# Norm statistics issued behind each sequence's last addition, epsilon folded into the aggregation, four identity products, and sink attention in 14 steps

### What does this kernel compute?

```python
def _layernorm(x, axis=-1, eps=1e-05):
    m = jnp.mean(x, axis=axis, keepdims=True)
    v = jnp.var(x, axis=axis, keepdims=True)
    return (x - m) / jnp.sqrt(v + eps)
...
    def _L2_attn_ref(hidden_states, Wq, bq, Wk, bk, Wv, bv, Wo, bo, sinks):
...
        q = jnp.einsum('bqm,muh->bquh', hidden_states, Wq) + bq
        k = jnp.einsum('bkm,mvh->bkvh', hidden_states, Wk) + bk
        v = jnp.einsum('bkm,mvh->bkvh', hidden_states, Wv) + bv
        cos, sin = _cos_sin(s, hidden_states.dtype)
        q = _interleaved_rope(q, cos, sin) * SCALE
        k = _interleaved_rope(k, cos, sin) * SCALE
        k = jnp.repeat(k, groups, axis=2)
        v = jnp.repeat(v, groups, axis=2)
        scores = jnp.einsum('bquh,bkuh->buqk', q, k)
...
        sink_logits = jnp.broadcast_to(sinks[None, :, None, None], (b, H, s, 1))
        combined = jnp.concatenate([scores, sink_logits], axis=-1)
        probs = jax.nn.softmax(combined.astype(jnp.float32), axis=-1)
...
    x = x + _L2_attn_ref(_layernorm(x, axis=-1), L2_attn_Wq, L2_attn_bq, L2_attn_Wk, L2_attn_bk, L2_attn_Wv, L2_attn_bv, L2_attn_Wo, L2_attn_bo, L2_attn_sinks)
    x = x + _L2_xattn_ref(_layernorm(x, axis=-1), ctx_2048, mask_BxS2_bk0)
...
```

### Which lines change?

Norm: the state of the norm is shared by all sublayers. `statistics` takes one sequence's statistics and their aggregation directly behind that sequence's last addition in the sublayer before; a third group of statistics, set once (count 0, mean 0, a sum of squares of 256 times epsilon), goes into the aggregation, so the variance comes out with epsilon in it. GpSimd's power for the next sublayer stands at the end of its program for this one. What experts' sublayers did under the power (splitting gate weights) now stands between the two normalised sequences. `WARM` is 4 in place of 8.

Sink attention: the same products, pieces and units, ordered in 14 steps with pieces sorted so that each sequence's k and first q come first; the output bias is added to `core.x` ahead of the steps; the subtraction of the maximum is issued apart from finding it; turn and values of a unit are in one step, its output products in the next; for the last unit VectorE multiplies in two halves and copies the second turned half.

```diff
@@ -30,13 +30,14 @@
 N = B * P
 LN_EPS = 1e-5
 
-WARM = 8
+WARM = 4
 
...
-SEMS = 125
+SEMS = 119
...
@@ -181,34 +188,50 @@
         core.nc.tensor.matmul(core.bank[1][:, D:D + P], core.ident, core.ident, start=True, stop=True)
 
 
+def statistics(core, dve, k, b):
+
+    nc = core.nc
+    if k >= len(SUBLAYERS):
+        return
+    if k:
+        dve.wait_ge(core.x_done, B * (k - 1) + b + 1)
+    nc.vector.bn_stats(core.stats[:, b, 0:6], core.x[:, b, :]).then_inc(core.stats_done, 1)
+    dve.wait_ge(core.stats_done, B * k + b + 1)
+    nc.vector.bn_aggr(core.mv[:, b, :], core.stats[:, b, :]).then_inc(core.mv_done, 1)
+
+
+def powers(core, pool, k):
+
+    for b in range(B):
+        pool.wait_ge(core.mv_done, B * k + b + 1)
+        core.nc.gpsimd.tensor_tensor(core.mv[:, b, 1:2], core.mv[:, b, 1:2], core.half, ALU.pow).then_inc(core.rstd_done, 1)
+
+
 def normalise(core, s, tokens=None, before_low=None, under_power=None, warm=WARM):
 
 
-    nc = core.nc
-    mv, rstd, half, xn, stats = s["mv"], s["rstd"], s["half"], s["xn"], s["stats"]
-    stats_done, mv_done, rstd_done, xn_done, turned, features_done = (
-        s["stats_done"], s["mv_done"], s["rstd_done"], s["xn_done"], s["turned"], s["features_done"])
+    nc, index = core.nc, s["index"]
+    xn, xn_done, turned, features_done = s["xn"], s["xn_done"], s["turned"], s["features_done"]
     turned_bank = [core.bank[b][:, 0:D].rearrange("p (k t) -> p k t", k=KD) for b in range(B)]
     of_sequence = lambda a, b: a[:, :, b * P:(b + 1) * P]
 
     def vector(dve):
-        nc.vector.memset(half, -0.5)
-        dve.wait_ge(core.x_loaded, 16)
-        nc.vector.bn_stats(stats[:, 0, :], core.x[:, 0, :]).then_inc(stats_done, 1)
+        if index == 0:
+
+            nc.vector.memset(core.half, -0.5)
+            nc.vector.memset(core.stats[:, :, 6:8], 0.0)
+            nc.vector.memset(core.stats[:, :, 8:9], D * LN_EPS).then_inc(core.eps_done, 1)
+            dve.wait_ge(core.x_loaded, 16)
+            dve.wait_ge(core.eps_done, 1)
+            for b in range(B):
+                statistics(core, dve, index, b)
         for b in range(B):
-            dve.wait_ge(stats_done, b + 1)
-            nc.vector.bn_aggr(mv[:, b, :], stats[:, b, :]).then_inc(mv_done, 1)
-            if b + 1 < B:
-                nc.vector.bn_stats(stats[:, b + 1, :], core.x[:, b + 1, :]).then_inc(stats_done, 1)
-            dve.wait_ge(mv_done, b + 1)
-            nc.vector.tensor_scalar(rstd[:, b:b + 1], mv[:, b, 1:2], LN_EPS, None, ALU.add).then_inc(s["eps_done"], 1)
-        if under_power is not None:
-            under_power(dve)
-        for b in range(B):
-            dve.wait_ge(rstd_done, b + 1)
+            dve.wait_ge(core.rstd_done, B * index + b + 1)
             out = xn[:, b, :] if tokens is None else tokens[:, b, :]
-            nc.vector.tensor_scalar(out, core.x[:, b, :], mv[:, b, 0:1], rstd[:, b:b + 1],
+            nc.vector.tensor_scalar(out, core.x[:, b, :], core.mv[:, b, 0:1], core.mv[:, b, 1:2],
                                     ALU.subtract, ALU.mult).then_inc(xn_done, 1)
+            if b == 0 and under_power is not None:
+                under_power(dve)
         if before_low is not None:
             before_low(dve)
         if "xl" in s:
@@ -219,9 +242,8 @@
                                         ALU.subtract).then_inc(features_done, 1)
 
     def gpsimd(pool):
-        for b in range(B):
-            pool.wait_ge(s["eps_done"], b + 1)
-            nc.gpsimd.tensor_tensor(rstd[:, b:b + 1], rstd[:, b:b + 1], half[:, b:b + 1], ALU.pow).then_inc(rstd_done, 1)
+        if index == 0:
+            powers(core, pool, index)
 
     def tensor(pe):
         pe.wait_ge(core.const_loaded, 16)
...
@@ -1240,8 +1261,9 @@
         rest(chunks - 1)
         dve.wait_ge(y_made, 1)
         for j in range(B):
-            last = nc.vector.tensor_tensor(core.x[:, j, :], y_bank[:, j * D:(j + 1) * D], core.x[:, j, :], ALU.add)
-        last.then_inc(core.sublayer_done, 1)
+            nc.vector.tensor_tensor(core.x[:, j, :], y_bank[:, j * D:(j + 1) * D], core.x[:, j, :],
+                                    ALU.add).then_inc(core.x_done, 1)
+            statistics(core, dve, block.index + 1, j)
 
 
...
@@ -2053,15 +2078,15 @@
     w = core.weights("L2a")
     proj = {n: w[n].rearrange("p (k n) -> p k n", k=KD) for n in "qkv"}
     wo = w["o"].rearrange("p (m n) -> p m n", m=16)
-    KINDS = ["k", "v", "q0", "q1", "q2", "q3"]
-    NK = len(KINDS)
-    NP, NU = 2 * NK, 8
-    ROPES = [n for n in range(NP) if KINDS[n % NK] != "v"]
-    NR = len(ROPES)
-    LAG_X = 3
-    SLOT = [6, 7, 9, 10, 12, 13, 14, 15, 16, 17, 18, 19]
-    LAG_T, LAG_O, LAG_Y = 2, 3, 4
-    STEPS = 20
+    PIECES = [(0, "k"), (0, "q0"), (0, "q1"), (0, "v"), (0, "q2"), (0, "q3"),
+              (1, "k"), (1, "q0"), (1, "v"), (1, "q1"), (1, "q2"), (1, "q3")]
+    ROPES = [j for j, (_, kind) in enumerate(PIECES) if kind != "v"]
+    PROJECT_AT = [-1, -1, 0, 1, 2, 3, 4, 5, 6, 6, 7, 8]
+    BIAS_AT = [-1, 0, 1, 1, 2, 3, 4, 5, 6, 6, 7, 8]
+    NR, NU = len(ROPES), 8
+    UNIT_AT, TOTAL_AT, TURN_AT, OUT_AT = 3, 4, 5, 6
+    STEPS = OUT_AT + NU
+    SHARED = 6
     SM = 3
     block = core.sublayer()
     sem = lambda n: core.sem(f"L2a_{n}")
@@ -2076,7 +2101,11 @@
         core.bank[0], core.bank[1], core.bank[2:4], core.bank[4:6], core.bank[6], core.bank[7])
 
 
-    piece_bank = lambda n: t_bank[1] if n % 2 == 1 and n < SLOT[LAG_T] else p_bank
+    piece_bank = lambda j: t_bank[1] if j % 2 == 1 and j < SHARED else p_bank
+
+    def inside(step, at):
+
+        return at <= step < at + NU
...
@@ -2098,15 +2129,15 @@
     def _(pool):
         n_gpsimd(pool)
         for step in range(STEPS):
-            if step in ROPES:
-                r = ROPES.index(step)
+            if step < NR:
+                r = step
                 pool.wait_ge(parts_done, r + 1)
                 if r >= 2:
                     pool.wait_ge(rope_turned, r - 1)
                 nc.gpsimd.tensor_tensor(turned_in[:, r % 2, :], cos_part[:, r % 2, :], sin_part[:, r % 2, :],
                                         ALU.add).then_inc(roped, 1)
-            if step in SLOT[:NU]:
-                u = SLOT.index(step)
+            if inside(step, TOTAL_AT) and step - TOTAL_AT < NU - 1:
+                u = step - TOTAL_AT
                 pool.wait_ge(total_inv, u + 1)
                 p8 = sm[:, u % SM, :, :].rearrange("p e (m d) -> p (e m) d", m=4)
                 nc.gpsimd.tensor_tensor(p8, p8, total[:, u % 2, :].unsqueeze(2).to_broadcast([P, 8, P]),
@@ -2114,34 +2145,32 @@
 
     @block.tensor
     def _(pe):
...
+        def project_all(pieces):
+            for j in pieces:
+                project(j)
+
         n_tensor(pe)
         pe.wait_ge(s["features_done"], B)
         pe.wait_ge(core.weights_loaded["L2a"], 16)
+        project_all([j for j, at in enumerate(PROJECT_AT) if at < 0])
         for step in range(STEPS):
-            if step < NP:
-                n, i, kind = step, step // NK, KINDS[step % NK]
-                rhs = proj["q"][:, :, 512 * int(kind[1]):512 * int(kind[1]) + 512] if kind[0] == "q" else proj[kind]
-                if n >= SLOT[LAG_T]:
-                    pe.wait_ge(piece_done, n)
-                elif n >= 2:
-                    pe.wait_ge(piece_done, n - 1)
-                for k in range(KD):
-                    last = nc.tensor.matmul(piece_bank(n)[:, :], xcur[:, k, i * P:(i + 1) * P], rhs[:, k, :],
-                                            start=(k == 0), stop=(k == KD - 1))
-                last.then_inc(piece_made, 1)
-            if step - LAG_X in ROPES:
-                r = ROPES.index(step - LAG_X)
-                pe.wait_ge(roped, r + 1)
-                if r:
-                    pe.wait_ge(rope_done, r)
-                for h in range(4):
-                    last = nc.tensor.transpose(x_bank[:, h * P:(h + 1) * P],
-                                               turned_in[:, r % 2, h * P:(h + 1) * P], core.ident)
-                last.then_inc(rope_turned, 1)
-            if step in SLOT[:NU]:
-                u = SLOT.index(step)
+            here = [j for j, at in enumerate(PROJECT_AT) if at == step]
+            if inside(step, UNIT_AT):
+                u = step - UNIT_AT
                 i, a = u // 4, u % 4
-                pe.wait_ge(rope_done, ROPES.index(NK * i + 2 + a) + 1)
+                pe.wait_ge(rope_done, ROPES.index(PIECES.index((i, f"q{a}"))) + 1)
                 if u:
                     pe.wait_ge(moved, u)
                 for m in range(4):
@@ -2150,33 +2179,51 @@
                                                 qT[e * HD:(e + 1) * HD, i, 4 * a + m, :],
                                                 kT[e * HD:(e + 1) * HD, i, a, :], start=True, stop=True)
                 last.then_inc(scores_made, 1)
-            if step in SLOT[LAG_T:LAG_T + NU]:
-                u = SLOT.index(step) - LAG_T
-                pe.wait_ge(p_done, u + 1)
```

(185 more changed lines are left out.)

87 lines of the change are left out of this document (28 added, 59 removed).

### Where does the old version spend its time?

How to read it: one execution, slowest core, us unless ns; L and a number is a source line. 1 busy time by engine, 2 the same in 40 slices (tenths; PEclk the granted TensorE clock), 3 DMA queues, 4 the chain that set the end, 5 groups by cost and what they waited for, 6 DMA issues and landing times. The chain is left out here.

```text
span 612.5 us, 10485 instructions; the slowest of 8 cores (599.1 to 612.5 us)
## 1 busy us (share of the span) xinstructions
PE 543.9 (89%) x3684; PEld 449.0 (73%) x3684; DVE 383.2 (63%) x1035; ACT 325.7 (53%) x718; POOL 262.6 (43%) x238
## 2 busy tenths in 40 slices
PE   5999987797799799999899989897899968889997
PEld 5999974454699699983568978744566657669997
DVE  3677856998455556677844434488987155455554
ACT  6877744998565455534556655202244232256663
POOL 2655632010385444405977544132442121137883
PEclk9999997999899899999999999987788867778999
DMA  8990019100470740006000019220000089110000
GB/s 233 327 305 3 2 38 328 65 2 1 159 264 2 263 158 2 1 1 241 2 1 1 2 58 341 87 89 1 1 0 1 0 285 357 54 48 1 2 2 18
DMA packets 4355, 57.32 MB, mean 94 GB/s; under 512 B 592, under 2 KB 976, under 8 KB 2128
## 3 DMA queue, kind: packets, MB, share of 16 engines
q1 hardware_dynamic: 4304, 56.66, 27.3%
HBM read 56.40 MB, written 0.26 MB: 93 GB/s over the span
## 5 line engine op out<-in xcount | busy, mean ns | idle before, releaser
L1089 POOL TENSOR_TENSOR exact_parts<-arena,exact_parts 128x768 fp32r<-128x768 f32 x39 | 72.0, 1849 | 19.6 <-PE bank L1147 14.2
L224 POOL TENSOR_TENSOR arena<-arena 128x1 f32<-128x1 f32 x24 | 12.8, 551 | 102.2 <-DVE arena L204 102.2
L1108 PE MATMUL bank<-exact_parts 128*128 128x256 f32 x156 | 42.2, 291 | 0.0
L1109 PE MATMUL bank<-exact_parts 128*128 128x256 f32 x156 | 41.8, 289 | 0.0
L1169 ACT ACTIVATE exact_parts<-arena 128x768 fp32r<-128x768 f32 x39 | 32.7, 839 | 8.5 <-DVE x_tokens L896 5.7
L181 PE MATMUL bank<-const_sb 128*128 128x128 f32 x152 | 27.5, 354 | 10.7 <-DMA const_sb<-in_const 4.3
L181 PEld LDWEIGHTS bank<-const_sb 128*128 128x128 f32 x152 | 25.3, 260 | 14.2 <-DMA const_sb<-in_const 4.3
L1114 PE MATMUL bank<-exact_parts 128*128 128x256 f32 x156 | 32.4, 293 | 1.1 <-POOL exact_parts L1089 1.1
L847 ACT ACTIVATE arena<-arena 128x256 f32<-128x256 f32 x64 | 29.1, 504 | 4.8 <-DVE arena L911 4.8
L1108 PEld LDWEIGHTS bank<-exact_parts 128*128 128x128 f32 x156 | 31.2, 200 | 0.0
L1109 PEld LDWEIGHTS bank<-exact_parts 128*128 128x128 f32 x156 | 31.1, 199 | 0.0
(11 more groups left out here) (404 smaller groups left out, 1839.8 us busy)
## 6 DMA issues: line engine op xcount, KB each, us to landing
arena<-in_w_L3f SPq DMA_DIRECT2D x1, 9616.0 KB, 33.5
arena<-in_w_L0a SPq DMA_DIRECT2D x7, 1280.0 KB, 21.1
arena<-in_w_L2a SPq DMA_DIRECT2D x1, 6800.0 KB, 24.4
arena<-in_w_L1a SPq DMA_DIRECT2D x1, 6280.0 KB, 22.5
arena<-in_w_L1x SPq DMA_DIRECT2D x1, 6272.0 KB, 21.9
arena<-in_w_L0f SPq DMA_DIRECT2D x1, 6088.0 KB, 22.6
arena<-in_w_L1f SPq DMA_DIRECT2D x1, 3608.0 KB, 13.8
arena<-in_w_L3sel SPq DMA_DIRECT2D x1, 1408.0 KB, 6.3
```

The costliest lines, as they stand in the source:

```text
L1089: nc.gpsimd.tensor_tensor(exact(wl[:, i % LOW_SLOTS, :]), chunk_w[:, c, :], wh[:, i % SLOTS, :], ALU.subtract).then_inc(wl_done, 1)
L1108: nc.tensor.matmul(banks[n], high[:, n * KD + k, :], xh[:, k, :], start=(k == 0), stop=False)
L1109: nc.tensor.matmul(banks[n], high[:, n * KD + k, :], xl[:, k, :], start=False, stop=False)
```

### How long did it take before?

| what | value |
|---|---|
| median of 3 runs | 617.98 us (614.91 to 649.24) |
| profiled execution, its own time | 614.26 us |
| its span, slowest core (core 7) | 612.5 us (cores 599.1 to 612.5) |
| TensorE / VectorE / ScalarE / GpSimd busy | 89% / 63% / 53% / 43% of the span |
| mean granted clock of core 7 | 0.922 of full |

### What was predicted before the run?

The prediction took VectorE and GpSimd's serial chain to bound the seams and TensorE the middle of sink attention. Gains of 5.5 us at seams and 5.5 us in sink attention, 11 us off 617, gave about 606 us, range 599 to 614.

### What happened to the run time?

Change in run time: +1.1%.

The changed kernel took 625.07 us against 617.92 us of the kernel before: ratio 1.0109, 95% interval 1.0077 to 1.0141. It is slower by 1.1%, outside the range of the prediction. The same kernel was measured twice more on other chips, beside the experiments: 0.9999 (0.9967 to 1.0031) and 0.9981 (0.9945 to 1.0016). So two things want explaining: why 11 us of forecast gain came out as nothing, and why the first measurement was another 1.1% to 1.3% worse.

What follows compares the result with a forecast made beforehand.

Steps and rivals of the forecast that it cites:

- Seams, 0.5 us each: Between sublayers: earlier statistics and power and no epsilon step shorten the VectorE and GpSimd chain, 0.5 us at each of eleven seams, about 5.5 us.
- The four dropped identity products save nothing by themselves: At the seams: the four dropped identity products end before the tokens are there, so dropping them alone gains nothing.
- Sink attention, 5.5 us: Sink attention, some 94 us: 1 to 2 us from its steps and 4 us from its tail, together 5.5 us.
- The forecast's own tail: Last reciprocal to end of output products, 12.9 us: halved VectorE multiply, last-half copy and earlier outputs of one unit save 4 us.
- The 1 to 2 us for the steps: Sink attention's shorter step lists: at most roughly 9 us with VectorE and TensorE both idle, TensorE the limit; gain 1 to 2 us.
- The strongest way to the other side: Sink attention: compressed steps form a ring of waits, clock falls below 0.79, 20 us longer, 631 us; slower by over 2%: 0.04.
- The clock after the longer gap: Three barriers, rival from the experiments: TensorE's longer idle time lets its clock fall to half, costing 3 us or more; no chance given.

### Why was the prediction wrong?

The forecast was 606 us, from 5.5 us gained at the seams between sublayers and 5.5 us in sink attention. The main cause of the miss, on every chip, is at the three seams with a barrier. There the change put the statistics and GpSimd's powers ahead of the barrier of all engines, which then waits for them. With these three alone moved back behind the barrier, the kernel took 0.9913 of the time before; with them ahead, 0.9999 and 0.9981 on two chips: 4.2 to 5.3 us of 615 lost. The new sink attention alone gains 6.8 us (0.9890); so the changes to the norms, forecast to gain 5.5 us, cost 5.6 to 6.7 us in all. The first measurement's ratio of 1.0109 lies another 7 to 8 us higher; that second part is told below, and its cause stays open.

**Seams, 0.5 us each: wrong.** The forecast applied one sum to eleven seams, and took that sum from the one seam into sink attention, without asking what the barrier there does to work put ahead of it, or which engine ends last at the others.

- VectorE's chain did become shorter, by more than assumed: without a barrier, the first tokens start 0.61 us after the last addition in place of 1.78, the second 1.45 in place of 2.30 (medians over cores, worked out from the timelines).
- Part of that is given back ahead of it, as the first sequence's statistics stand between the two additions: on core 4, at the seam into sink attention, the two additions took 1.42 us (396.23 to 397.65) in place of 0.76 us.
- At the three barriers nothing can hide behind the barrier, since the work is ahead of it and every engine waits. TensorE's identity products, which overlapped with the statistics, now start with the tokens already in the making. On core 4 the turning began 4.1 us after the last addition, where it was 3.1 us before (392.20 to 395.25 in its timeline) and 2.7 us on a core with the statistics behind the barrier. From the last product of the sublayer before to the turning, the three took 5.6, 3.8 and 3.5 us before, 5.8 to 6.4, 5.6 and 4.2 to 4.7 us after, and 3.8, 3.5 and 3.2 us with the statistics behind the barrier.
- In front of the experts, ScalarE now ends last. Before, on core 4 (last addition at 158.40), TensorE's turning held it for 0.22 us:

```profile
159.19 1.36 ACT L1186 ACTIVATE exact_parts<-arena 128x1408 fp32r<-128x1408 f32 x1
...
160.57 1.28 ACT L1188 ACT_TABLE_LOAD   x1
...
162.07 0.81 ACT L239 ACTIVATE exact_parts<-bank 128x256 fp32r<-128x256 f32 x2 [0.22 <-PE bank L232]
```

After, on core 4 (last addition at 160.16):

```profile
160.95 1.36 ACT L1207 ACTIVATE exact_parts<-arena 128x1408 fp32r<-128x1408 f32 x1
...
162.32 1.28 ACT L1209 ACT_TABLE_LOAD   x1
163.62 0.66 ACT L261 ACTIVATE exact_parts<-bank 128x256 fp32r<-128x256 f32 x2
```

Its weight splits and its table load take 3.4 us from the seam in both, so features come at 3.67 us before and 3.46 us after, though the tokens were 1.2 us earlier: 0.2 us of 1.2 arrives. What absorbed the gain at the other seams without a barrier was not measured one by one.

With the statistics back behind the three barriers the whole norm part is worth nothing that shows: 0.9913 with four identity products and 0.9927 with eight, against 0.9890 for the new sink attention with the norms untouched. The 4 us forecast for these eight seams did not come.

**The four dropped identity products save nothing by themselves: right for the time,** as just said. The reason given (they end before the tokens are there) stopped being true behind the barriers, where four of them took 2.05 us at half clock and held up the turning. Nor did the forecast have a term for the clock: cores spent 27 to 48 us at half clock before and 56 to 89 us after (added up from the granted clock in the profiled executions). Its price was not separated from that of the products themselves: with the statistics behind the barriers, eight products in place of four brought the time at half clock from 48 to 76 us down to 27 to 61 us, and the ratio was 0.9927 in place of 0.9913.

**Sink attention, 5.5 us: right in size, wrong in where.** Alone in the kernel before it gave 6.8 us (0.9890, interval 0.9859 to 0.9922). The forecast had 4 us in the tail and 1 to 2 in the steps. Measured on core 4 at a clock of 0.96: 3.5 us up to the first search for a unit's maximum, 4.0 us between first and last, and 1.2 us lost from there to the end. The forecast's own tail, from the last reciprocal to the end, went from 11.4 to 11.7 us. The step that failed there is the belief that a quicker multiply of the last unit moves the end. Before, on core 4, TensorE turned that unit as soon as GpSimd had multiplied it:

```profile
472.10 1.90 POOL L2112 TENSOR_TENSOR arena<-arena 128x1024 f32<-128x1024 f32 x1 [4.39 <-DVE arena L2237]
...
474.05 1.09 PE L2160 MATMUL bank<-const_sb,arena 128*128 128x128 f32 x8
```

In the changed kernel, core 4:

```profile
472.09 1.29 DVE L2355 TENSOR_TENSOR arena<-arena 128x512 f32<-128x512 f32 x2
...
473.74 1.08 PE L2217 MATMUL bank<-arena 128*64 128x512 f32 x4 [1.25 <-ACT arena L2244]
474.75 1.99 PE L2228 MATMUL bank<-arena 128*128 128x256 f32 x8
...
476.58 1.04 PE L2192 MATMUL bank<-const_sb,arena 128*128 128x128 f32 x8
...
479.41 3.72 PE L2228 MATMUL bank<-arena 128*128 128x256 f32 x16
```

VectorE has multiplied both halves by 473.38, but TensorE runs its list in order, with the values and outputs of earlier units ahead, and turns the last unit at 476.58, 3.2 us later. And the output products of two units are still left to the end, 16 records in 3.72 us, as before.

The 1 to 2 us for the steps were too few (7.5 us came up to the last maximum). Their room was read on core 7, whose clock was 0.79 there: TensorE busy 65.99 and VectorE 65.65 of 75 us. On core 4 it was:

```profile
400.00:475.00 75.00, 59.26 (x337) 36.09 (x335) 64.08 (x115) 24.77 (x46) 27.73 (x18) 0.95 0.00 1
```

That is the stretch, its length, then TensorE, weight loads, VectorE, ScalarE and GpSimd busy, and the granted clock: TensorE idles 15.7 us and not 9. Nor do the two engines idle together for 9 us, as the forecast had it: on core 7 each idled 9 us, both at once 0.5 us (worked out from the timeline). The other half of the argument held: the limit on gains in the middle is TensorE, which is busy 15.00 of 15 us from 440 to 455 us now, where it was 12.42 before. Here the Trainium skill is of use, in "Perfetto Trace Analysis", section "Identifying the Most-Contended Engine": it says that TensorE's busy share of products is a poor measure of how near it is to its peak, and points, among other things, to the share of weight loads. The rows agree with the first: TensorE counts as busy throughout on core 4 (15.00 of 15 us, 91 records) and on core 7 (20.00 of 20 us, 96 records), yet core 7, at 0.81, issues 4.8 records per us where core 4 issues 6.1; the weight loads are 63% and 59% of these windows, which differ far less than the rates do.

**The strongest way to the other side,** a packed sink attention under a lower clock, was named with a price of 20 us. The packing alone did not bring the lower clock: in the kernel before, with eight products and its own norms, the new sink attention ran four times with no core's mean clock under 0.94. But it bears on what that clock costs: on the slowed cores sink attention took 95.2 and 95.4 us before (at 0.81 and 0.80) and 94.6 to 97.0 us after (at 0.80 and 0.78), where a core at 0.96 went from 91.00 to 85.94. That is the likely second part of the first measurement. All eight of its executions had four to eight cores at a mean clock under 0.915, the profiled one four cores with spans of 614.5 to 620.8 us, while its other cores ended at 600.9 to 613.2. On such cores the gain of sink attention is gone and the loss at the barriers stays: core 7, at 0.81 through sink attention in both traces, went from a span of 612.5 to 618.6 us. On the other two chips the changed kernel had two or more cores under 0.915 in 1 of 10 and 3 of 11 executions, the kernel before in 4 of 20 and 3 of 19, and the changed kernel took what the kernel before took. That the low clock is the chip's and the moment's, and not brought on by the change, is what these counts suggest. It is not shown for the first chip: the kernel before was profiled once there, with two cores at 0.81 through sink attention (mean clocks 0.924 and 0.922) against four after, and how often it ran so stays open.

**The clock after the longer gap** was a rival for the barrier loss. Filling TensorE's idle time ahead of the barriers with four identity products cut its longest piece from 3.76 to 1.51 us and left the time at 614.21 us against 614.09. The idle gap is thus not the loss; by the interval some 2 us of it may be. The loss came with the statistics and powers ahead of the barrier, and behind it the products stand in the path, at half clock even with the gap filled. How the loss divides between the later crossing, these products and their clock was not measured.

### What carries over to other kernels?

Before moving work ahead of a barrier of all engines, ask what ran beside it after the barrier: hidden work becomes work that everybody waits for. Read a gain from the engine that ends last at each seam (here ScalarE's table load before the experts, and TensorE's own order of work in the tail), not from the chain that was shortened; and a unit's last step moves the end only if the in-order engine that takes it up has nothing older ahead. Read the room for a gain on a core at full clock as well as on the slowest one. Packing one engine full gained 5 us at full clock and nothing where that engine's clock was 0.8, and the same kernel measured 1.0109, 0.9999 and 0.9981 on three chips, so a change of 1% needs more than one chip.

### What did the runs show of the hardware?

The lower clock of 0.81, neither of TensorE's two levels of half and full, came on pairs of cores in the profiled execution after: on cores 2 and 3 and on 6 and 7, for 113 to 134 us each, with none on 0, 1, 4 and 5. With four identity products ahead of the barriers it came on cores 4 and 5 alone:

```profile
core 3: 607.0 us, clock 0.944
core 4: 614.4 us, clock 0.914
core 5: 614.6 us, clock 0.913
core 6: 602.0 us, clock 0.960
```

The Trainium skill's page "TensorE: Matmul & The Clock Gate", section "Seeing it yourself", tells of a limiter that takes a whole die to 13/16 of the clock once three of its cores run dense matmuls. The level agrees with the 0.81 of these rows. The reach does not in these two executions, and here the measurement decides: all eight cores ran the same products, and two or four of them were held. Other executions fit a whole die better: one of the changed kernel's took 645.38 us with mean clocks of 0.830 to 0.840 on cores 0 to 3 and 0.926 to 0.945 on the others.

And the clock was at half behind a barrier although TensorE had idled only 1.09 us just ahead and had run products before that at a granted clock of 1.00: eight matmul records took 1.94 us there (granted clock 0.53), against 1.13 us (1.00) in the kernel with the statistics behind the barrier, where it had idled 1.74 us.
